# A decoder layer on eight cores: a projection of cross-attention issued one step later, and two sums of weight magnitudes given to VectorE

## The chip, the cores and the metric

The kernel runs on the 8 cores of one Trainium2 chip. The metric is the device time in microseconds of the slowest core. Each core has five engines that run their own instruction streams and meet at semaphores: TensorE (PE in the profile, its weight loads PEld), VectorE (DVE), ScalarE (ACT), GpSimd (POOL) and SyncE (SP), whose queue issues the DMAs.

## The reference

A decoder layer on x of shape (16, 256, 256), in float32:

```
x = x + self_attention(layernorm(x))            # causal, 16 heads of 64, rotary
x = x + cross_attention(layernorm(x), ctx)      # 16 heads of 16, keys and values from ctx
x = x + ffn(layernorm(x))                       # bit_linear, depthwise conv of 3 taps, silu, bit_linear

weight_quant(w): scale = 1 / clip(mean(abs(w)), 1e-5);  clip(round(w * scale), -1, 1) / scale
```

The two numbers mean(abs(w1)) and mean(abs(w2)), over 256 x 1024 weights each, are what the magnitude sums of this text are for.

## The kernel before

Each core takes two batches, b = 0 and b = 1. The work is written as software-pipelined steps: every engine has a function step(b, t) for each attention, with t = 0 to 15, and t is the head whose scores are handled. A head passes through several steps. TensorE makes the scores of two heads together in an odd step, for heads t+1 and t+2 of the numbering (scores_of_two). VectorE takes the row maxima (nmax, L1183). ScalarE takes the exponentials and their sums (exp, L1096). VectorE takes the reciprocals (L1188), GpSimd multiplies them in (L999). TensorE transposes the probabilities three steps after (L1324, T_LAG = 3), VectorE or ScalarE copies them out of PSUM (L1192, L1089, C_LAG = 4), and TensorE multiplies four heads by their values after five (L1340, V_LAG = 5). The order of the work on each engine is the order in which the code calls these pieces; nothing is reordered.

Into these steps other work is hung at numbered steps. Cross-attention of a batch needs queries, keys and values. They are projected in halves (u = 0, 1) into one PSUM bank, pj, which is pair0. The first halves are made in steps 8 to 13 of the batch before. The second half of the keys is projected in step 14 of the batch before, and the second half of the queries in step 0 of the batch itself (Q1_STEP): 12 matmuls of 128x256 by project_q, then ScalarE writes the high part q_hi (queries, L1057, Q1_HI_STEP), then VectorE the rest q_lo (L1161, Q1_LO_STEP) and the mixed keys k_mix (L1169, K1_MIX_STEP). The values are projected in step 2 (V_STEP, 12 matmuls) once q_lo has freed the bank, and ScalarE copies them out in step 4 (V_COPY_STEP, L1081), which frees it again. The scores of heads 8 to 15, issued from step 7 on, are the first to read the second halves.

All of this is the same for both batches; for b = 1 these are the steps around 141 to 154 us of the span. In steps 6 to 11 of b = 1 TensorE also runs three matmuls before each step whose results nothing reads (keep_busy in cross_attention, L1394). They write to pj, and so they wait until both batches' values have been copied out (v_done).

The feed-forward part comes after cross-attention, and its preparation is hung into the same steps. The weights w1 and w2 (1 MB each, SBUF tiles f_w_in) are loaded by SyncE. ScalarE makes four magnitude sums in b = 0 (sum_weights, L1611): two halves of 128x1024 of w1 in steps 10 and 11, two of w2 in steps 12 and 13. TensorE adds them over the partitions in step 15 (L1832), VectorE makes the means from them (mean_of_weights, L1691), and TensorE's next matmuls into that bank, the values of heads 8 to 11 of b = 0, wait for the mean. GpSimd then scales the weights (round_weights, L1576) in the first eight steps of b = 1, VectorE bounds them (L1699) and ScalarE writes the result (finish_weights, L1620).

Of the kernel before, what the change touches and what calls it, by code (L numbers as in the profile page):

```python
# [8 lines left out]
ALU = mybir.AluOpType  # L9
ACT = mybir.ActivationFunctionType  # L10
AX = mybir.AxisListType
# [815 lines left out]
def cross_attention(nc, memory, core, t, before):  # L827
# [107 lines left out]
    Q0_STEP, Q0_HI_STEP, Q0_LO_STEP = 11, 12, 13  # L935
    K1_STEP, K1_FULL_STEP, K1_SIGN_STEP = 14, 14, 14

    K1_MIX_STEP, Q1_STEP, Q1_HI_STEP, Q1_LO_STEP, V_STEP, V_COPY_STEP = 1, 0, 0, 1, 2, 4

    ctx_cols = t["ctx_t"].rearrange("(k p) (b t) -> b p k t", p=P, t=T)  # L940

# [104 lines left out]
    def scalar(act):  # L1046
        def split_xt(b):

            act.wait_ge(xt_ready.sem, xt_ready.after(b, 1))
            nc.scalar.copy(flat(xt[0][:, :, :]), pj[:, :]).then_inc(xt_hi_done.sem, 1)  # L1050

        def queries(b, u):

            act.wait_ge(q_ready.sem, q_ready.after(b, u + 1))
            for n in range(2):
                g = 2 * u + n
                last = nc.scalar.activation(q_hi[:, g, :], pj[:, T * n:T * n + T], ACT.Identity,  # L1057
                                            bias=bias_q[:, g:g + 1])
            last.then_inc(q_hi_done.sem, 1)

        def keys(b, u):

            if b == 0 and u == 0:
                act.wait_ge(consts_loaded, 80)
                wait_for_moves(act)

                nc.scalar.mul(bias_k4[:, :], bias_k[:, :], 0.25).then_inc(bias_made, 1)
                act.wait_ge(bias_made, 1)
            act.wait_ge(k_ready.sem, k_ready.after(b, u + 1))
            act.wait_ge(k_mix_done.sem, k_mix_done.after(b, 0))  # L1070
            for n in range(2):
                g = 2 * u + n
                last = nc.scalar.activation(k_full[:, u, n, :], pj[:, T * n:T * n + T], ACT.Identity,
                                            bias=bias_k4[:, g:g + 1], scale=0.25)
            last.then_inc(k_full_done.sem, 1)

        def values(b):

            act.wait_ge(v_ready.sem, v_ready.after(b, 1))
            act.wait_ge(v_cleared, 1)  # L1080
            nc.scalar.copy(v_tok[:, :, :, 0:16],  # L1081
                           pj[:, :].rearrange("p (t h c) -> p t h c", t=TT, c=16)).then_inc(v_done.sem, 1)

        def step(b, t, first, live, more):
            h = t - C_LAG
            if copied_by_scalar(b, h) and (h < 0 and not first or h >= 0 and live):
                act.wait_ge(t_ready.sem, t_ready.after(b, h + 1))
                done = pt_odd_done if h % 2 else pt_even_done
                nc.scalar.copy(prob_t[:, t_slot(b, h), :], t_bank[h % 2][:, :]).then_inc(done.sem, 1)  # L1089
            if live:  # L1090
                act.wait_ge(nmax_done.sem, nmax_done.after(b, t + 1))
                if t >= 4 or not first:
                    act.wait_ge(t_ready.sem, t_ready.after(b, t - 3))
                for q in range(TT):
                    at = slice(T * q, T * q + T)
                    last = nc.scalar.activation(prob[:, t % 4, at], s_bank(b, t)[:, at], ACT.Exp,  # L1096
                                                bias=nmax[:, t % 4, q:q + 1],
                                                accum_out=den[:, t % 4, q:q + 1])
                last.then_inc(exp_done.sem, 1)
            h = t - V_LAG  # L1100
            if h % 4 == 3 and (h < 0 and not first or h >= 0 and live):
                g = h // 4
                act.wait_ge(pv_done.sem, pv_done.after(b, g + 1))
                if b * 4 + g >= 4:

                    act.wait_ge(o_ready.sem, o_ready.after(b, g - 3))
                nc.scalar.activation(yt[0][:, g % 4, :], y_bank[:, 0:T], ACT.Identity,
                                     bias=bias_v[:, g % 4:g % 4 + 1]).then_inc(y_hi_done.sem, 1)
            if live and t == Q1_HI_STEP:
                queries(b, 1)  # L1110
            if live and t == V_COPY_STEP:
                values(b)
            if more and t == XT_HI_STEP:
                split_xt(b + 1)
            if more and t == K0_FULL_STEP:
                keys(b + 1, 0)
            if more and t == Q0_HI_STEP:
                queries(b + 1, 0)
            if more and t == K1_FULL_STEP:
                keys(b + 1, 1)  # L1120

        def start(n):

            if n == 0:
                wait_for_weights_memory(act)
            weights.split_hi(nc, act, n)

        return start, step

    def vector(dve):  # L1130
# [49 lines left out]
        def step(b, t, first, live, more):  # L1180
            if live:
                dve.wait_ge(s_ready.sem, s_ready.after(b, t + 1))
                nc.vector.tensor_reduce(nmax[:, t % 4, :], s_bank(b, t)[:, :].rearrange("p (n k) -> p n k", k=T),  # L1183
                                        axis=AX.X, op=ALU.max, negate=True).then_inc(nmax_done.sem, 1)
            if t >= 1 and live or t == 0 and not first:
                h = t - 1
                dve.wait_ge(exp_done.sem, exp_done.after(b, h + 1))
                nc.vector.reciprocal(rden[:, h % 4, :], den[:, h % 4, :]).then_inc(rden_done.sem, 1)  # L1188
            h = t - C_LAG
            if not copied_by_scalar(b, h) and (h < 0 and not first or h >= 0 and live):  # L1190
                dve.wait_ge(t_ready.sem, t_ready.after(b, h + 1))
                nc.vector.tensor_copy(prob_t[:, t_slot(b, h), :], t_bank[0][:, :]).then_inc(pt_even_done.sem, 1)  # L1192
            if live and t == Q1_LO_STEP:
                queries(b, 1)
            if live and t == K1_MIX_STEP:
                keys(b, 1)
            if more and t == XT_LO_STEP:
                split_xt(b + 1)
            if more and t == K0_MIX_STEP:
                keys(b + 1, 0)  # L1200
            if more and t == Q0_LO_STEP:
                queries(b + 1, 0)
            if more and t == STAT_STEP:
                statistics(b + 1)
            if more and t == NORM_STEP:
                normalise_x(b + 1)
            h = t - V_LAG - 1 if live else t - V_LAG
            if h % 4 == 3 and (h < 0 and not first or h >= 0 and live):
                g = h // 4
                dve.wait_ge(y_hi_done.sem, y_hi_done.after(b, g + 1))  # L1210
                nc.vector.scalar_tensor_tensor(yt[1][:, g % 4, :], y_bank[:, 0:T], bias_v[:, g % 4:g % 4 + 1],
                                               yt[0][:, g % 4, :].bitcast(f32), ALU.add,
                                               ALU.subtract).then_inc(y_lo_done.sem, 1)
            if t == V_LAG + 2 and not first:
                output(b - 1)
# [10 lines left out]
    def tensor(pe):  # L1226
# [132 lines left out]
        def step(b, t, first, live, more):  # L1359
# [5 lines left out]
            h = t - V_LAG  # L1365
# [3 lines left out]
            h = t - T_LAG  # L1369
            if h < 0 and not first or h >= 0 and live:  # L1370
                transposes(b, h, first)
            h = t - V_LAG
            if live and t == Q1_STEP:
                project_q(b, 1)
            if live and t == V_STEP:
                project_v(b)
            if more and t == XT_STEP:
                transpose_xn(b + 1)
# [36 lines left out]
def feed_forward(nc, memory, core, t, before, cross, out):  # L1415
# [5 lines left out]
    F = 1024  # L1421
# [18 lines left out]
    w_abs = sb("w_abs", [P, 2, 2])  # L1440
# [238 lines left out]
    def vector(dve):  # L1679
# [6 lines left out]
        def all_done():  # L1686
            dve.wait_ge(w_step, step[0])

        def mean_of_weights():
            dve.wait_ge(w_sum_ready, 1)  # L1690
            done(nc.vector.tensor_scalar(w_mean[:, :], sum_bank, 1.0 / (D * F), 1e-5, ALU.mult, ALU.max))  # L1691
# [120 lines left out]
        def output(b):  # L1812

            dve.wait_ge(top2_done.sem, top2_done.after(b, 1))
            for t in range(TT):
# [2 lines left out]
                                               top2[:, b, 3, t:t + 1], x2[:, b, t, :],  # L1818
                                               ALU.mult, ALU.add).then_inc(out_done.sem, 1)

        return (mean_of_weights, bound_weights, statistics, centre_x, scale_x, quantise_x, scale_h, other_taps,
                largest, scales, copy_row2, scale_act, round_act, output)

    def tensor(pe):
# [134 lines left out]
def decoder_layer(nc, t, out):  # L1959

    with ExitStack() as ctx:
# [92 lines left out]
        def _(act):  # L2054
# [15 lines left out]
            for b in range(B):  # L2070
                for h in HEADS:
# [4 lines left out]
                        sum_weights(0, 0)  # L2076
                    if b == 0 and h == 11:
                        sum_weights(0, 1)
                    if b == 0 and h == 12:
                        sum_weights(1, 0)  # L2080
                    if b == 0 and h == 13:
                        sum_weights(1, 1)
                    if b == LAST and h in (5, 7, 9, 11):
                        finish_weights(0, slice(256 * (h - 5), 256 * (h - 5) + 512))
                    if b == LAST and h == 12:
# [33 lines left out]
        def _(dve):  # L2119
            a_start, a_step = attention.vector(dve)  # L2120
            x_start, x_step = cross.vector(dve)
            (mean_of_weights, bound_weights, statistics, centre_x, scale_x, quantise_x, scale_h, other_taps,
             largest, scales, copy_row2, scale_act, round_act, output) = forward.vector(dve)
            a_start()

# [8 lines left out]
            for b in range(B):  # L2134
                for h in HEADS:
                    if b == 0 and h < attention.drain:
                        a_step(B, h, False, False, False)
                    x_step(b, h, b == 0, True, b < LAST)
                    if b == 0 and h == 15:
                        mean_of_weights()  # L2140
                    if b == LAST and h in (3, 5):
# [187 lines left out]
```

## Time and profile before

| what | us |
|---|---|
| runs of the kernel, median of 3 | 213.06 |
| lowest and highest of them | 211.94, 213.2 |
| the profiled execution, its own time | 212.2 |
| the span of its slowest core (core 1) | 210.0 |
| the spans of the other cores | 208.6 to 209.9 |

The span goes from the first to the last instruction of a core. The 2.2 us between 212.2 and 210.0 lie outside it. The TensorE clock granted was 1.000 of full speed on every core throughout.

### The profile page before, as it was taken

What the parts mean: (1) busy time and instruction counts of PE and PEld (TensorE: products, weight loads), DVE (VectorE), ACT (ScalarE), POOL (GpSimd) and SP (SyncE); (2) the same over time, 40 slices, a digit from 0 to 9 for tenths busy, and PEclk for the clock granted to TensorE, in tenths of its full rate; (3) what the DMA queues carried; (4) which work ended last, traced back from release to release, by engine and by line L of the source; (5) the groups of instructions that cost most, each with busy time, mean ns of one, the idle gap of its engine ahead of it and who ended that gap; (6) DMA issues with size and microseconds to landing.
All of it is one profiled execution on the core that took longest, in us unless ns stands there. A gap on an engine that the chain in (4) does not pass through costs nothing.

```text
span 210.0 us, 4604 instructions; the slowest of 8 cores (208.6 to 210.0 us)
## 1 busy us (share of the span) xinstructions
PE 197.6 (94%) x1520; PEld 155.3 (74%) x1520; DVE 159.4 (76%) x406; ACT 137.7 (66%) x414; POOL 128.3 (61%) x217
## 2 busy tenths in 40 slices
PE   8998999999999999999999989879999999989884
PEld 8976467765887688778778858676788876868773
DVE  2169967999789635877837698655979979799995
ACT  2102276485557856888857789996798796666660
POOL 1227487589778735845862787939699777107400
PEclk9999999999999999999999999999999999999999
DMA  5873861467113379200000039100000000000002
GB/s 158 190 254 101 228 160 41 102 182 196 26 41 89 75 144 280 56 5 0 3 0 0 3 69 291 48 2 0 3 0 3 2 0 3 0 0 2 3 0 100
DMA packets 13063, 15.01 MB, mean 71 GB/s; under 512 B 2672, under 2 KB 9584, under 8 KB 13040
## 3 DMA queue, kind: packets, MB, share of 16 engines
q1 hardware_dynamic: 12848, 14.46, 26.2%
q8 instruction: 12, 0.20, 0.4%
q10 hardware_dynamic: 192, 0.26, 0.4%
q14 instruction: 11, 0.09, 0.1%
HBM read 10.00 MB, written 0.52 MB: 50 GB/s over the span
## 4 chain that ended last, share of the span: by engine, by line
PE 69%; DVE 16%; ACT 6%; POOL 4%; issue 3%; DVEq 0%; POOLq 0%; ACTq 0%
PE turned L732 5%; PE turned L1324 5%; PE score L718 4%; PE y L748 4%; PE out_bank L638 4%; PE turned L806 4%; PE out_bank L683 4%; PE pair L683 4%; PE out_bank L640 3%; PE out_bank L639 3%; POOL x_prob L999 2%; DVE f_act_out L1801 2%; PE y L1340 2%; PE pair L718 2%; PE pair L1231 2%
## 5 line engine op out<-in xcount | busy, mean ns | idle before, releaser
L999 POOL TENSOR_SCALAR x_prob<-x_prob,x_rden 128x256 f32<-128x256 f32 x64 | 31.9, 511 | 14.0 <-DVE x_rden L1188 14.0
L383 POOL TENSOR_TENSOR s_rotated<-s_straight,s_crossed 128x512 f32<-128x512 f32 x16 | 20.9, 1304 | 16.4 <-DVE s_crossed L544 16.2
L397 POOL TENSOR_SCALAR s_prob<-s_prob,s_rden 128x128 f32<-128x128 f32 x32 | 19.9, 620 | 13.5 <-DVE s_rden L579 13.3
L1096 ACT ACTIVATE x_prob<-score,x_nmax 128x256 f32<-128x256 f32 x44 | 20.9, 492 | 4.4 <-DVE x_nmax L1183 4.4
L1324 PE MATMUL turned<-ident,x_prob 128*128 128x128 f32 x128 | 20.3, 283 | 2.0 <-ACT x_prob_t L1089 1.6
L1324 PEld LDWEIGHTS turned<-ident,x_prob 128*128 128x128 f32 x128 | 13.6, 140 | 8.0 <-POOL x_prob L999 3.2
L573 DVE TENSOR_REDUCE s_nmax<-score 128x1 f32<-128x128 f32 (+1 forms) x42 | 12.9, 347 | 5.0 <-PE score L721 4.9
L1183 DVE TENSOR_REDUCE x_nmax<-score 128x2 f32<-128x512 f32 x22 | 14.9, 679 | 1.6 <-PE pair L1308 1.6
L732 PE MATMUL turned<-ident,s_prob 128*128 128x128 f32 x96 | 15.3, 273 | 0.4 <-ACT s_prob_t L453 0.4
L399 POOL TENSOR_SCALAR s_prob<-s_prob,s_rden 128x256 f32<-128x256 f32 x32 | 15.2, 476 | 0.0
L459 ACT ACTIVATE s_prob<-score,s_nmax 128x128 f32<-128x128 f32 x21 | 7.8, 373 | 11.1 <-DVE s_nmax L573 11.1
L453 ACT COPY s_prob_t<-turned 128x384 f32<-128x384 f32 x24 | 11.6, 484 | 5.0 <-PE turned L732 5.0
L718 PE MATMUL score<-s_kq 64*128 64x128 f32 (+1 forms) x84 | 14.7, 349 | 0.1
L471 ACT ACTIVATE s_yt_hi<-y,s_bias_v 128x256 fp32r<-128x256 f32 x16 | 7.6, 477 | 10.1 <-PE y L750 9.9
L542 DVE SCALAR_TENSOR_TENSOR s_straight<-out_bank,s_bias_qk,s_tables 128x256 f32<-128x256 f32 x16 | 7.6, 478 | 7.5 <-PE out_bank L683 7.3
L732 PEld LDWEIGHTS turned<-ident,s_prob 128*128 128x128 f32 x96 | 11.4, 140 | 1.9 <-issue 1.1
L1089 ACT COPY x_prob_t<-turned 128x512 f32<-128x512 f32 x19 | 11.6, 610 | 1.5 <-PE turned L1324 1.4
L683 PE MATMUL pair<-s_xt,s_wqk 128*128 128x256 f32 x48 | 11.5, 382 | 0.7 <-DVE s_crossed L544 0.6
L1903 PE MATMUL score<-f_h,f_tap_diag 128*128 128x256 f32 x48 | 11.6, 381 | 0.0
L590 DVE SCALAR_TENSOR_TENSOR s_yt_lo<-y,s_bias_v,s_yt_hi 128x256 fp32r<-128x256 f32 x16 | 7.6, 477 | 4.2 <-ACT s_yt_hi L471 4.2
L683 PEld LDWEIGHTS pair<-s_xt,s_wqk 128*128 128x128 f32 x48 | 8.8, 190 | 2.4 <-issue 1.2
L718 PEld LDWEIGHTS score<-s_kq 64*128 64x128 f32 x84 | 8.3, 186 | 2.9 <-issue 1.3
(246 smaller groups left out, 682.9 us busy)
## 6 DMA issues: line engine op xcount, KB each, us to landing
s_kq<-s_rotated SPq DMA_DIRECT2D x60, 64.0 KB, 2.1
s_wqk<-a_w_qk SPq DMA_DIRECT2D x8, 256.0 KB, 6.0
f_w_in<-f_w SPq DMA_DIRECT2D x2, 1024.0 KB, 8.9
s_wv<-a_w_v SPq DMA_DIRECT2D x2, 512.0 KB, 7.5
x<-x SPq DMA_DIRECT2D x2, 256.0 KB, 5.5
x<-a_w_o SPq DMA_DIRECT2D x1, 512.0 KB, 7.0
s_stage<-a_w_o SPq DMA_DIRECT2D x1, 512.0 KB, 8.9
x_prob<-c_w_k SPq DMA_DIRECT2D x1, 512.0 KB, 4.9
```

The lines of the kernel that those rows point to most:

```text
L383: nc.gpsimd.tensor_tensor(rotated[:, g % 2, :, n % 2, :], straight[:, n % 2, :, :], crossed[:, n % 2, :, :], ALU.add).then_inc(rotated_don ...
L397: nc.gpsimd.tensor_scalar(pr[:, 0:P], pr[:, 0:P], rden[:, h % 4, 0:1], 1.0, ALU.mult, ALU.mult)
L399: nc.gpsimd.tensor_scalar(pr[:, P:TRI], pr[:, P:TRI], rden[:, h % 4, 1:2], 1.0, ALU.mult, ALU.mult).then_inc(prob_done.sem, 1)
L453: nc.scalar.copy(prob_t[:, h % 4, :], t_bank[h % 2][:, 0:TRI]).then_inc(pt_act_done.sem, 1)
L573: last = nc.vector.tensor_reduce(nmax[:, t % 4, q:q + 1], s_bank(b, t)[:, keys], axis=AX.X, op=ALU.max, negate=True)
L683: last = mm(bank[:, T * half:T * half + T], wqk[:, k, at], xt[b][:, k, :], start=(k == 0), stop=(k == KT - 1))
L718: mm(bank[:, at:at + keys], kq[b][r, h // 2, 1, tok], kq[b][r, h // 2, 0, 0:keys], start=(q == 0), stop=False)
L732: last = nc.tensor.transpose(t_bank[h % 2][:, P * n:P * n + P], prob[:, h % 4, P * n:P * n + P], ident[:, :])
L999: last = nc.gpsimd.tensor_scalar(pr, pr, rden[:, h % 4, q:q + 1], 1.0, ALU.mult, ALU.mult)
L1096: last = nc.scalar.activation(prob[:, t % 4, at], s_bank(b, t)[:, at], ACT.Exp, bias=nmax[:, t % 4, q:q + 1], accum_out=den[:, t % 4, q:q ...
L1183: nc.vector.tensor_reduce(nmax[:, t % 4, :], s_bank(b, t)[:, :].rearrange("p (n k) -> p n k", k=T), axis=AX.X, op=ALU.max, negate=True).th ...
L1324: last = nc.tensor.transpose(t_bank[h % 2][:, T * k + P * q:T * k + P * q + P], prob[:, h % 4, T * q + P * k:T * q + P * k + P], ident[:, :])
```

## The change

Two edits.

The six step numbers of the second halves become pairs, one number for each batch. For b = 0 they are as before. For b = 1 the query projection goes from step 0 to 1, its ScalarE part from 0 to 2, its VectorE part from 1 to 3, the mixed keys from 1 to 4, the projection of the values from 2 to 3 and the copy of the values from 4 to 5.

The two sums of w2 leave ScalarE's steps 12 and 13 of b = 0 and are made in the same steps by VectorE, each as one reduction with absolute values over 128x1024 elements.

```
-    K1_MIX_STEP, Q1_STEP, Q1_HI_STEP, Q1_LO_STEP, V_STEP, V_COPY_STEP = 1, 0, 0, 1, 2, 4
+    K1_MIX_STEP, Q1_STEP, Q1_HI_STEP, Q1_LO_STEP, V_STEP, V_COPY_STEP = (
+        (1, 4), (0, 1), (0, 2), (1, 3), (2, 3), (4, 5))
...
-            if live and t == Q1_STEP:
+            if live and t == Q1_STEP[b]:
                 project_q(b, 1)
-            if live and t == V_STEP:
+            if live and t == V_STEP[b]:
                 project_v(b)
...
+        def sum_weights(n, half):
+
+            dve.wait_ge(weights_loaded[n], 16)
+            nc.vector.tensor_reduce(w_abs[:, half, n:n + 1], flat(w_in[n][:, :, :])[:, F * half:F * half + F],
+                                    axis=AX.X, op=ALU.add, apply_absolute_value=True).then_inc(w_abs_done, 1)
...
-                    if b == 0 and h == 12:
-                        sum_weights(1, 0)
-                    if b == 0 and h == 13:
-                        sum_weights(1, 1)
...
                     x_step(b, h, b == 0, True, b < LAST)
+                    if b == 0 and 12 <= h < 14:
+                        sum_weights(1, h - 12)
```

The first place is VectorE at steps 12 to 14 of b = 0 in cross-attention. x_nmax are the row maxima of heads 13 and 14, f_w2_in the second weights, f_w_abs their sums. Before:

```order
L1192 COPY x_prob_t<-turned0 128x512 [waits x_t_ready]
L1183 TENSOR_REDUCE x_nmax<-score0 128x2 [waits x_s_ready]
L1188 RECIPROCAL x_rden<-x_den 128x2 [waits x_exp_done]
L1161 SCALAR_TENSOR_TENSOR x_q_lo<-pair0,x_bias_q,x_q_hi 128x256 [waits x_q_hi_done]
L1161 SCALAR_TENSOR_TENSOR x_q_lo<-pair0,x_bias_q,x_q_hi 128x256
L1211 SCALAR_TENSOR_TENSOR x_yt_lo<-y,x_bias_v,x_yt_hi 128x256 [waits x_y_hi_done]
L1183 TENSOR_REDUCE x_nmax<-pair1 128x2 [waits x_s_ready]
```

and after:

```order
L1193 COPY x_prob_t<-turned0 128x512 [waits x_t_ready]
L1693 TENSOR_REDUCE f_w_abs<-f_w2_in 128x1 [waits f_w2_loaded]
L1184 TENSOR_REDUCE x_nmax<-score0 128x2 [waits x_s_ready]
L1189 RECIPROCAL x_rden<-x_den 128x2 [waits x_exp_done]
L1162 SCALAR_TENSOR_TENSOR x_q_lo<-pair0,x_bias_q,x_q_hi 128x256 [waits x_q_hi_done]
L1162 SCALAR_TENSOR_TENSOR x_q_lo<-pair0,x_bias_q,x_q_hi 128x256
L1212 SCALAR_TENSOR_TENSOR x_yt_lo<-y,x_bias_v,x_yt_hi 128x256 [waits x_y_hi_done]
L1693 TENSOR_REDUCE f_w_abs<-f_w2_in 128x1 [waits f_w2_loaded]
L1184 TENSOR_REDUCE x_nmax<-pair1 128x2 [waits x_s_ready]
```

Each of the two maxima now stands behind a sum; on ScalarE the two sums are gone.

The second place is ScalarE at steps 4 and 5 of b = 1: x_yt_hi closes heads 12 to 15 of b = 0, x_v_tok is the copy of the values, x_prob_t<-turned1 the copy of head 1, and the two rows on score1 the exponentials of head 5. Before:

```order
L1107 ACTIVATE x_yt_hi<-y,x_bias_v 128x256 [waits x_pv_done]
L1081 COPY x_v_tok<-pair0 128x32x16 [waits x_v_cleared,x_v_ready]
L1089 COPY x_prob_t<-turned1 128x512 [waits x_t_ready]
L1096 ACTIVATE x_prob,x_den<-score1,x_nmax 128x256 [waits x_t_ready,x_nmax_done]
L1096 ACTIVATE x_prob,x_den<-score1,x_nmax 128x256
L1620 ACTIVATE f_w1_q<-f_w1_in,f_minus_round 128x512 [waits f_w1_bounded,f_consts_made]
```

and after:

```order
L1108 ACTIVATE x_yt_hi<-y,x_bias_v 128x256 [waits x_pv_done]
L1090 COPY x_prob_t<-turned1 128x512 [waits x_t_ready]
L1097 ACTIVATE x_prob,x_den<-score1,x_nmax 128x256 [waits x_t_ready,x_nmax_done]
L1097 ACTIVATE x_prob,x_den<-score1,x_nmax 128x256
L1082 COPY x_v_tok<-pair0 128x32x16 [waits x_v_cleared,x_v_ready]
L1621 ACTIVATE f_w1_q<-f_w1_in,f_minus_round 128x512 [waits f_w1_bounded,f_consts_made]
```

The copy of the values has moved behind the copy of head 1 and the exponentials of head 5.

The third place is TensorE after the changed steps 3 to 6 of b = 1 (of each group of matmuls only the piece that waits and its neighbours matter): the last matmuls of the value projection, the values of heads 12 to 15, the transposes of head 1.

```order
L1232 MATMUL pair0<-x_wv_hi,x_ctx_hi 128x256
L1233 MATMUL pair0<-x_wv_lo,x_ctx_hi 128x256
L1234 MATMUL pair0<-x_wv_hi,x_ctx_lo 128x256
L1341 MATMUL y<-x_prob_t,x_v_tok 32x256 [waits x_y_lo_done,x_pt_odd_done,x_pt_even_done]
L1341 MATMUL y<-x_prob_t,x_v_tok 32x256 x7
L1325 MATMUL turned1<-ident,x_prob 128x128 [waits x_pt_odd_done,x_prob_done]
L1325 MATMUL turned1<-ident,x_prob 128x128 x3
```

Before, at that place:

```order
L1324 MATMUL turned0<-ident,x_prob 128x128 [waits x_pt_even_done,x_prob_done]
L1324 MATMUL turned0<-ident,x_prob 128x128 x3
L1340 MATMUL y<-x_prob_t,x_v_tok 32x256 [waits x_y_lo_done,x_pt_odd_done,x_pt_even_done]
L1340 MATMUL y<-x_prob_t,x_v_tok 32x256 x7
L1324 MATMUL turned1<-ident,x_prob 128x128 [waits x_pt_odd_done,x_prob_done]
```

The value projection has come to stand right ahead of the values of heads 12 to 15; it stood ahead of the scores of heads 4 and 5. Likewise the query projection now stands behind the scores of heads 2 and 3 and the transposes of head 14, where it stood ahead of them. TensorE issues the same instructions as before, in this other order.

## Rows read from the trace of the kernel before

**Rows 1.** The page's head.
```profile
span 210.0 us, 4604 instructions; the slowest of 8 cores (208.6 to 210.0 us)
```

**Rows 2.** Chain that ended last, 126 to 180 us: start us, us, what.
```profile
146.34 0.88 DVE x_q_lo L1161 x2
```

**Rows 3.** Windows: length, busy us of PE, PEld, DVE, ACT, POOL; clock, DMA share, GB/s.
```profile
154.90:168.00 13.10, 13.08 (x132) 10.85 (x133) 11.69 (x35) 11.42 (x37) 11.57 (x22) 1.00 0.01 2
```

**Rows 4.** VectorE's timeline: start us, us, instruction, [idle before <-releaser].
```profile
133.55 0.68 DVE L1183 TENSOR_REDUCE x_nmax<-score 128x2 f32<-128x512 f32 x1
...
136.72 0.47 DVE L1211 SCALAR_TENSOR_TENSOR x_yt_lo<-y,x_bias_v,x_yt_hi 128x256 fp32r<-128x256 f32 x1
137.11 0.68 DVE L1183 TENSOR_REDUCE x_nmax<-pair 128x2 f32<-128x512 f32 x1
...
142.12 0.16 DVE L1691 TENSOR_SCALAR f_w_mean<-y 128x2 f32<-128x2 f32 x1 [1.65 <-PE y L1832]
```

**Rows 5.** VectorE by line and shape: count | busy us, mean ns | idle before.
```profile
L573 DVE TENSOR_REDUCE s_nmax<-score 128x1 f32<-128x256 f32 x21 | 8.7, 413 | 0.0
L573 DVE TENSOR_REDUCE s_nmax<-score 128x1 f32<-128x128 f32 x21 | 5.9, 281 | 5.0 <-PE score L721 4.9
L1699 DVE TENSOR_SCALAR f_w_in<-f_w_in 128x1024 f32<-128x1024 f32 x4 | 3.0, 747 | 0.2 <-POOL f_w_in L1576 0.2
L69 DVE TENSOR_TENSOR s_wo_lo<-x,s_wo_hi 128x1024 fp32r<-128x1024 f32 x1 | 1.9, 1931 | 0.0
L1720 DVE TENSOR_REDUCE f_top<-f_centred 128x2 f32<-128x512 f32 x2 | 1.4, 685 | 0.1
```

**Rows 6.** ScalarE's timeline.
```profile
139.17 0.56 ACT L1096 ACTIVATE x_prob<-pair,x_nmax 128x256 f32<-128x256 f32 x1
...
143.10 0.48 ACT L1096 ACTIVATE x_prob<-score,x_nmax 128x256 f32<-128x256 f32 x1 [0.69 <-DVE x_nmax L1183]
...
148.90 0.47 ACT L1096 ACTIVATE x_prob<-score,x_nmax 128x256 f32<-128x256 f32 x1 [1.20 <-DVE x_nmax L1183]
...
152.74 0.59 ACT L1081 COPY x_v_tok<-pair 128x512 f32<-128x512 f32 x1
153.21 0.62 ACT L1089 COPY x_prob_t<-turned 128x512 f32<-128x512 f32 x1
153.68 0.51 ACT L1096 ACTIVATE x_prob<-score,x_nmax 128x256 f32<-128x256 f32 x1
...
154.59 0.76 ACT L1620 ACTIVATE f_w_q<-f_w_in,f_minus_round 128x512 bf16<-128x512 f32 x1
```

**Rows 7.** TensorE's timeline.
```profile
137.54 0.63 PE L1324 MATMUL turned<-ident,x_prob 128*128 128x128 f32 x4 [1.37 <-ACT x_prob_t L1089]
...
140.42 0.35 PE L1306 MATMUL score<-x_k_mix,x_q_hi 32*128 32x256 f32 x1
...
143.33 0.66 PE L1324 MATMUL turned<-ident,x_prob 128*128 128x128 f32 x4
...
146.93 0.63 PE L1324 MATMUL turned<-ident,x_prob 128*128 128x128 f32 x4 [0.24 <-ACT x_prob_t L1089]
...
149.97 0.38 PE L1306 MATMUL pair<-x_k_mix,x_q_hi 32*128 32x256 f32 x1 [0.31 <-ACT x_prob L1096]
...
151.23 1.07 PE L1340 MATMUL y<-x_prob_t,x_v_tok 128*32 128x256 f32 x16
152.23 0.66 PE L1324 MATMUL turned<-ident,x_prob 128*128 128x128 f32 x4
...
153.97 0.83 PE L1394 MATMUL pair<-ident 128*128 128x128 f32 x6
154.92 0.66 PE L1324 MATMUL turned<-ident,x_prob 128*128 128x128 f32 x4
```

**Rows 8.** The tile f_w_in: its DMA issues, and the time to landing.
```profile
L1539 SPq DMA_DIRECT2D f_w_in<-f_w x2: 431/449/467, 122.1 to 122.6; - x2
...
DMA to landing us min/median/max: 7.5/8.9/10.3
```

More of the change, by code:

```diff
@@ L1108, in step @@
                                      bias=bias_v[:, g % 4:g % 4 + 1]).then_inc(y_hi_done.sem, 1)
-            if live and t == Q1_HI_STEP:
+            if live and t == Q1_HI_STEP[b]:
                 queries(b, 1)
-            if live and t == V_COPY_STEP:
+            if live and t == V_COPY_STEP[b]:
                 values(b)
@@ L1192, in step @@
                 nc.vector.tensor_copy(prob_t[:, t_slot(b, h), :], t_bank[0][:, :]).then_inc(pt_even_done.sem, 1)
-            if live and t == Q1_LO_STEP:
+            if live and t == Q1_LO_STEP[b]:
                 queries(b, 1)
-            if live and t == K1_MIX_STEP:
+            if live and t == K1_MIX_STEP[b]:
                 keys(b, 1)
@@ L1819, in output @@
                                                ALU.mult, ALU.add).then_inc(out_done.sem, 1)
-        return (mean_of_weights, bound_weights, statistics, centre_x, scale_x, quantise_x, scale_h, other_taps,
+        return (sum_weights, mean_of_weights, bound_weights, statistics, centre_x, scale_x, quantise_x, scale_h, other_taps,
                 largest, scales, copy_row2, scale_act, round_act, output)
@@ L2121, in _ @@
             x_start, x_step = cross.vector(dve)
-            (mean_of_weights, bound_weights, statistics, centre_x, scale_x, quantise_x, scale_h, other_taps,
+            (sum_weights, mean_of_weights, bound_weights, statistics, centre_x, scale_x, quantise_x, scale_h, other_taps,
              largest, scales, copy_row2, scale_act, round_act, output) = forward.vector(dve)
```

## The prediction

> **What bounds the kernel now.** I read three views in this order. The page's head gives 210.0 us on the slowest core [rows 1]; the profiled execution's own time was 212.2, so 2.2 us lie around the span. The chain that ended last says what to look at: at the place that the first edit touches it leaves TensorE, waits for ScalarE's q_hi and runs through VectorE's q_lo at 146.34 [rows 2]. The windows then show what follows: from 154.9 to 168 us TensorE is busy 13.08 of 13.10 us [rows 3]. There it is the bound, partly by its own fillers, the keep_busy matmuls. So time saved ahead of 154.9 reaches the end only if TensorE itself enters that stretch earlier, and the row to forecast is its transposes of head 3 at 154.92 [rows 7]. Further on the same instructions stand in the same order; I let the shift found there run to the end.
>
> TensorE's waits ahead of it are small: 1.37 us for ScalarE's copy at 137.54, then 0.24 at 146.93 and 0.31 at 149.97 [rows 7]. The large waits of 142 to 149 us are on the other engines, as ScalarE's 1.20 at 148.90 [rows 6]. That limits what the reordering can give: at most 0.24 + 0.31 = 0.55 us, beside what comes from the sums.
>
> **The sums.** ScalarE loses two sums of 1.04 us each, start to start; its copy of head 9, and with it the 1.37 us wait, come about 1 us earlier. VectorE gains two reductions over 1024 elements. None of this shape is in the trace. A reduction grows from 281 to 413 ns between 128 and 256 elements, 0.132 us for 128 more, and one of 512 elements out of SBUF takes 685 ns [rows 5]; four times 0.132 on top give 1.21 us. The nearest rows on either side of that are a bound of the weights over 1024 elements at 0.75 us and a subtraction over 1024 elements with two SBUF inputs at 1.93 [rows 5]. I take 1.21, since the 512-element row is the same operation from the same memory, and keep both ends. As records on VectorE overlap by some 0.08 (136.72 + 0.47 against 137.11 [rows 4]), the next instruction moves by 1.13.
>
> The first sum delays the maxima of head 13 from 133.55 to 134.68. ScalarE comes to that head's exponentials only at 136.2 (137.22 less 1.04), so this is hidden. The second sum stands after x_yt_lo, whose input still comes at its old time, and ahead of the maxima of head 14: they start at 137.11 + 1.13 = 138.24 and end at 138.92 [rows 4]. ScalarE, by then idle, starts the exponentials at 138.96; before, full, it started them at 139.17. From such an idle start to TensorE's scores it takes 149.97 - 148.90 = 1.07 us [rows 6, 7]. So TensorE's scores of heads 0 and 1 start at 140.03 in place of 140.42: **-0.4 us**. Of 1 us taken from ScalarE the wait on VectorE keeps 0.6. What hung behind these scores (the addition of the sums, the mean at 142.12 for which VectorE waited 1.65 us, the values behind it) follows them by the same 0.4 [rows 4].
>
> **The reordering.** It adds and removes no instruction, no DMA and no queue entry; no DMA waits for any moved step. Ahead of the query projection TensorE now has the scores of heads 2 and 3, which wait for the exponentials of head 0. Those started at 143.10, from idle: now 142.7, and the scores can start 1.07 later, at 143.77. TensorE ends the transposes of head 13 at 143.33 + 0.66 - 0.4 = 143.59 [rows 6, 7]. A new wait: **+0.2**. Behind it the two old waits go, **-0.55**: the copy of head 13 runs during the scores, the exponentials of head 2 (their maxima no longer behind q_lo and k_mix) end near 146.6, some 1.2 us ahead of the scores of heads 4 and 5, and q_lo ends near 148.5 against a value projection at about 148.8. TensorE therefore comes to the keep_busy matmuls at 153.97 - 0.4 + 0.2 - 0.55 = 153.22.
>
> There a second wait appears, which the trace of before shows no time for. These matmuls write the bank that the value copy frees. That copy stood behind x_yt_hi at 152.74 and was done at 153.33, 0.6 us early. Now it stands behind the copy of head 1 and the exponentials of head 5, and those stand behind the values of heads 12 to 15 and the transposes of head 1, which have the value projection ahead of them. The values of 12 to 15 start 153.97 - 151.23 = 2.74 before TensorE reaches the fillers: 150.48. Transposes of head 1: 1.00 later, done 0.66 after, 152.14 [rows 7]. ScalarE: copy 0.47 (153.21 to 153.68), exponentials 0.91 (153.68 to 154.59), value copy 0.59 [rows 6]: 152.14 + 1.97 = 154.11. With a hand-over of 0.03 the fillers start at 154.14, 0.17 later than before, and TensorE waits 0.9 for them. Behind the waiting matmul are the transposes of head 3, the output product and all scores from head 8 on. The fillers' record is 0.83 long, so the transposes of head 3 start at 154.9 to 155.0; before, 154.92, held there for 0.1 by GpSimd's normalised head 3, which is now ready. **Sum at that row: 0.0** (153.22 + 0.9 + 0.83 against 154.92). ScalarE is earlier there than before and its exponentials of head 6 hold nothing up.
>
> **A rule beside a row.** While VectorE reduces, GpSimd multiplies probabilities, and the 1.93 us row shows what VectorE's work on 1024 elements can cost in company [rows 5]. The Trainium skill, SBUF — State Buffer, section "Who interferes with whom", says that VectorE and GpSimd share a port pair which an instruction with two SBUF inputs can have to wait for, and that a reduction on this chip never uses it. By that rule the 1.93 row, a subtraction of two SBUF tiles, says nothing about the sums; the 685 ns row, a mean of two of which one ran beside GpSimd's multiplications, agrees with the rule. The sum would stay at 1.21 and the slow rival below would fall away.
>
> **The rivals.** The first: *the value copy does not hold TensorE*. For it speaks that 0.17 us is the difference of two long sums, and that the copy needs no data from head 5; against it, that the code puts it behind head 5's exponentials, which cannot start before head 1 is transposed. Then TensorE keeps 0.2 + 0.55 less: 153.97 - 153.22 = 0.75 earlier at the fillers, and 0.1 more where GpSimd held it: -0.85, which gives 211.35 on the profile's scale.
>
> The second, on the other side: *GpSimd slows VectorE's sums*. Place: steps 12 and 13 of the first batch, where the maxima of head 14 stand behind the second sum. At 1.93 each, the first ends at 135.4, the maxima of head 13 at 136.0, q_lo starts at 136.05 in place of 135.92 and the second sum at 137.24; the maxima of head 14 end at 139.75. That is 0.83 later than in my forecast, and everything behind moves with it: +0.83, or 213.0. It costs anything at all from a sum of about 1.25 us on, so the point is close; that it costs 0.8 needs GpSimd's company in both.
>
> The third: *the change does not get its data in time*. VectorE reads w2 from 133.55, ScalarE read it 2.2 us later. The transfer was issued at 122.6 and landed within 10.3: 132.9 [rows 8]. Only 0.65 us are left. A landing 1.5 us later would move the maxima of head 13 by 0.85 more, to 136.2 at their end, about where ScalarE needs them: nothing to +0.2, 212.3.
>
> **How the numbers follow.** My forecast, the gain of 0.95 us spent on two new waits, has 60 in 100, with its own range of -0.4 to +0.4. The value copy in time: 20. The slowed sums: 10. Weights late: 5. The last 5 are for what I can't name. On the profile's scale the forecast is 212.2. The three runs shown have a median of 213.06 and reach down to 211.94; the profiled execution lies 0.86 below their median. I put the predicted time at 212.8, between the two, as a change of 0.0 moves neither. The range takes the costs' ends on both sides: a sum at 0.75 gives 0.46 more, with the copy in time -1.3; the slowed sums +0.8. With the runs' own spread that is 211.3 to 214.1. A measurement of this kernel can tell about 1% from no change, 2.1 us. No case here reaches it by its own terms; for the unnamed ones and the spread I leave 0.08 on either side.
>
> **What would show each step.** Right: VectorE's two reductions near 1.2 us; the exponentials of head 14 start when their maxima end, near 138.95; the scores of heads 2 and 3 come ahead of the query projection after a wait of 0.2 for ScalarE; no waits of 0.24 and 0.31 behind; then a wait of 0.7 to 1 us at the first keep_busy matmuls, released by ScalarE's copy of the values; the transposes of head 3 within 0.4 of 154.92. Wrong: no wait at the fillers and that row below 154.3; reductions above 1.4 us; a VectorE wait for a DMA at 133.5; or a new wait behind 154.9, where I let the shift run on unchanged.

## The result, and the profile after

The changed kernel is slower: a median of 214.68 us over 20 runs against 212.81 over 20 runs of the kernel before, and a ratio of 1.0052 with a 95% interval of 1.0029 to 1.0075. That lies beyond the noise, and 214.68 lies above the range of 211.3 to 214.1. Four executions of the changed kernel, with two or more cores at a mean clock of about 0.86, and one of the kernel before took 230 us and more; the counts below leave such executions out, and the ratios leave out also those over 1.5% above their kernel's fastest, here the profiled one at 216.11.

The head of its page:

```profile
span 213.9 us, 4602 instructions; the slowest of 8 cores (209.3 to 213.9 us)
```

The first thing to read after is the view of the cores, not the chain. The columns are the span and the mean granted TensorE clock:

```profile
core 0: 213.9 us, clock 0.983
core 1: 209.3 us, clock 1.000
core 2: 210.1 us, clock 1.000
core 3: 209.9 us, clock 1.000
...
core 6: 212.5 us, clock 0.984
core 7: 211.8 us, clock 0.984
```

Before, the slowest core took 210.0 us [rows 1] and no core was under a clock of 1.000. Now five cores lie between 209.3 and 210.1, and three with a lower clock at 211.8 to 213.9. These are two different questions: what did the change do on a core that kept its clock, and why do some lose it?

**A core that kept its clock.** Core 2 is one of them. Its timeline of TensorE, the answer to [rows 7]:

```profile
136.61 0.63 PE L1325 MATMUL turned<-ident,x_prob 128*128 128x128 f32 x4 [0.34 <-ACT x_prob_t L1090]
...
140.22 0.35 PE L1307 MATMUL score<-x_k_mix,x_q_hi 32*128 32x256 f32 x1 [0.80 <-ACT x_prob L1097]
...
142.13 1.07 PE L1341 MATMUL y<-x_prob_t,x_v_tok 128*32 128x256 f32 x16 [0.25 <-DVE f_w_mean L1698]
143.14 0.66 PE L1325 MATMUL turned<-ident,x_prob 128*128 128x128 f32 x4
143.98 0.39 PE L1307 MATMUL score<-x_k_mix,x_q_hi 32*128 32x256 f32 x2 [0.18 <-ACT x_prob L1097]
...
150.51 1.07 PE L1341 MATMUL y<-x_prob_t,x_v_tok 128*32 128x256 f32 x16
151.51 0.66 PE L1325 MATMUL turned<-ident,x_prob 128*128 128x128 f32 x4
...
154.40 0.94 PE L1395 MATMUL pair<-ident 128*128 128x128 f32 x6 [0.97 <-ACT x_v_tok L1082]
155.17 0.60 PE L1325 MATMUL turned<-ident,x_prob 128*128 128x128 f32 x4
```

The two new waits are there, 0.18 ahead of the scores of heads 2 and 3 and 0.97 at the fillers. The old 1.37 us wait has become 0.34 and 0.80. VectorE's and ScalarE's timelines of the same core, for [rows 4] and [rows 6]:

```profile
133.65 1.21 DVE L1693 TENSOR_REDUCE f_w_abs<-f_w_in 128x1 f32<-128x1024 f32 x1
134.78 0.68 DVE L1184 TENSOR_REDUCE x_nmax<-score 128x2 f32<-128x512 f32 x1
...
137.21 1.21 DVE L1693 TENSOR_REDUCE f_w_abs<-f_w_in 128x1 f32<-128x1024 f32 x1
138.34 0.68 DVE L1184 TENSOR_REDUCE x_nmax<-pair 128x2 f32<-128x512 f32 x1
```

```profile
139.05 0.47 ACT L1097 ACTIVATE x_prob<-pair,x_nmax 128x256 f32<-128x256 f32 x1 [1.66 <-DVE x_nmax L1184]
...
153.76 0.58 ACT L1082 COPY x_v_tok<-pair 128x512 f32<-128x512 f32 x1
```

A sum takes 1.21 us, without a wait for the DMA, and the maxima stand 1.13 behind its start. During the first sum GpSimd (the last busy figure ahead of the clock) worked all the time, during the second not at all:

```profile
133.65:134.86 1.21, 1.04 (x16) 0.42 (x4) 1.21 (x3) 1.21 (x7) 1.21 (x3) 1.00 0.00 0
137.21:138.42 1.21, 1.21 (x12) 1.21 (x11) 1.21 (x3) 0.18 (x2) 0.00 (x0) 1.00 0.02 7
```

In the window of [rows 3] core 2 has TensorE busy for all of it:

```profile
154.90:168.00 13.10, 13.10 (x135) 10.87 (x134) 11.40 (x33) 11.50 (x38) 10.67 (x21) 1.00 0.01 1
```

Since cores start at different times, I measure from the start of the scores of heads 14 and 15 of the first batch, on every core (us; from TensorE's timelines and the spans):

| | scores 0, 1 | transposes of head 3 | end of span |
|---|---|---|---|
| before, 8 cores | 5.56 to 5.58 | 20.06 to 20.10 | 75.05 to 75.18 |
| after, 5 cores at clock 1.0 | 5.26 to 5.28 | 20.16 to 20.51 | 75.05 to 75.38 |
| after, core 0 | 5.27 | 21.36 | 76.25 |
| after, cores 6 and 7 | 5.27 | 22.82, 22.85 | 77.74, 78.09 |

On cores that kept their clock next to nothing was won or lost. The loss is on the other three, and it comes ahead of the transposes of head 3, but for 0.3 us on core 7.

**A core that lost it.** Core 6 by windows: length, busy us of PE, PEld, DVE, ACT and POOL, then the clock. Before:

```profile
134.00:138.00 4.00, 2.62 (x25) 2.28 (x22) 2.80 (x7) 4.00 (x12) 2.30 (x7) 1.00 0.02 4
138.00:142.00 4.00, 3.64 (x41) 2.70 (x39) 1.72 (x7) 3.30 (x13) 2.46 (x6) 1.00 0.01 2
142.00:144.00 2.00, 2.00 (x20) 1.89 (x16) 1.10 (x3) 1.19 (x5) 2.00 (x5) 1.00 0.00 0
```

and after:

```profile
138.00:142.00 4.00, 2.96 (x31) 2.56 (x33) 2.39 (x8) 3.13 (x11) 2.11 (x5) 1.00 0.00 0
142.00:144.00 2.00, 2.00 (x20) 1.08 (x20) 2.00 (x6) 1.30 (x6) 2.00 (x6) 0.65 0.00 0
144.00:146.00 2.00, 2.00 (x13) 1.51 (x12) 0.97 (x3) 1.62 (x6) 2.00 (x6) 0.50 0.00 0
146.00:148.00 2.00, 2.00 (x11) 2.00 (x10) 1.65 (x5) 1.02 (x4) 2.00 (x5) 0.50 0.04 8
148.00:150.00 2.00, 2.00 (x14) 2.00 (x13) 0.00 (x0) 0.87 (x3) 2.00 (x5) 0.64 0.00 0
```

Soon after 142 the granted clock falls to 0.50, the 1.2 GHz level, and it is back at 2.4 GHz before 150. TensorE had been busy 2.96 of the 4 us ahead of the fall, against 3.64 before. That share alone does not tell a core that falls: before, with the old wait in it, the stretch from 134 to 138 had only 2.62 and no fall behind it, and core 2 of the changed kernel, at the same place of its work, was busy for as little as core 6 and kept its clock:

```profile
138.18:142.18 4.00, 2.95 (x31) 2.56 (x32) 2.39 (x8) 3.13 (x11) 2.11 (x5) 1.00 0.00 0
```

Core 6's timeline shows the same waits as on core 2, and then instructions that take longer:

```profile
136.43 0.63 PE L1325 MATMUL turned<-ident,x_prob 128*128 128x128 f32 x4 [0.33 <-ACT x_prob_t L1090]
...
140.03 0.35 PE L1307 MATMUL score<-x_k_mix,x_q_hi 32*128 32x256 f32 x1 [0.79 <-ACT x_prob L1097]
...
143.22 1.12 PE L1325 MATMUL turned<-ident,x_prob 128*128 128x128 f32 x4
```

Four transposes take 1.12 us in place of 0.66. Core 0 was at the low clock from 145 to 149, cores 6 and 7 from 141 or 142 to 149 or 150; the long ones cost 2.6 to 3.0 us, the short one 1.1 to 1.2. (Core 0 had also been low at 25 to 29 us, far ahead of the change.) The Trainium skill, TensorE: Matmul & The Clock Gate, section "Part 1: The HAM clock gate", says that a gate lets the array run at 2.4 GHz while it is busy and at 1.2 when it has not been, and that the moment at which the clock rises differs from run to run of one kernel. The trace agrees on the two levels, 0.50 and 1.00. Whether the clock falls differs here too: of eight cores with one program three fell, with TensorE busy 2.96 of the 4 us ahead on core 6 and no wait there longer than 0.79 us.

Over all 16 executions of the changed kernel that count here, this one among them, 47 of 128 cores had a mean clock under 0.995. The 12 executions with a core at 0.984 or less took 213.8 to 216.1 us; the other four, three of them with cores at 0.99, took 212.2 to 213.0. A short fall is often hidden, since the cores' spans differ by over 1 us without it; the long ones, or two short ones on a core, set the time.

### The profile page after: what moved, and what is told of

Same layout as the page of the kernel before. It is cut to its first block, busy times and chain, and to the rows that moved or that the text cites. A ratio compares the mean times of both kernels' runs of the same rounds, so it can differ in the third digit from the quotient of the medians.

```text
span 213.9 us, 4602 instructions; the slowest of 8 cores (209.3 to 213.9 us)
## 1 busy us (share of the span) xinstructions
PE 199.2 (93%) x1520; PEld 156.0 (73%) x1520; DVE 161.5 (75%) x408; ACT 136.4 (64%) x410; POOL 128.7 (60%) x217
## 4 chain that ended last, share of the span: by engine, by line
PE 66%; DVE 14%; DMA 7%; ACT 6%; issue 2%; POOL 2%; SPq 1%; ACTq 1%; DVEq 0%; POOLq 0%
PE turned L1325 5%; PE turned L732 5%; PE y L748 4%; PE score L718 4%; PE out_bank L638 4%; DMA s_tables<-rope 4%; PE y L1341 3%; PE out_bank L640 3%; PE out_bank L639 3%; DMA s_kq<-s_rotated 3%; ACT x_prob L1097 3%; PE pair L683 3%; DVE f_act_out L1808 2%; PE out_bank L700 2%; PE pair L718 2%
## 5 line engine op out<-in xcount | busy, mean ns | idle before, releaser
L1097 ACT ACTIVATE x_prob<-pair,x_nmax 128x256 f32<-128x256 f32 x20 | 9.4, 485 | 3.5 <-DVE x_nmax L1184 3.5
L1307 PE MATMUL score<-x_k_mix,x_q_hi 32*128 32x256 f32 x44 | 10.2, 340 | 0.8 <-ACT x_prob L1097 0.8
```

## The experiments

My theory A: the loss is the clock, which falls on some cores near 142 us behind waits that the moved sums make. The rivals: B, it comes from the reordering and its wait for the value copy, the clock being chance; and C, falls are as frequent in every kernel.

Two counts are used. In a profiled execution, how many of its eight cores were at the low clock somewhere between 136 and 150 us. And over all compared executions of a kernel, the share of cores whose mean clock was under 0.995; this counts a lower clock anywhere in the span, of whatever level. Kernels of one group ran on one chip, beside runs of the kernel before.

### First group

The first kernel, sums only:

```
-        (1, 4), (0, 1), (0, 2), (1, 3), (2, 3), (4, 5))
+        (1, 1), (0, 0), (0, 0), (1, 1), (2, 2), (4, 4))
```

> The changed kernel with all six step numbers of the second batch as before; only the two sums of the second weights stand on VectorE. Theory A (the loss is TensorE's clock: on about a third of the cores it falls to half at about 142 us, behind waits of 0.34, 0.79 and 0.25 us that the moved sums make): these waits are all here, so such falls appear in some of the cores, undisturbed cores are 0.3 us shorter than before from the scores of heads 14 and 15 to the end (74.8 in place of 75.1), and the ratio to before is 1.002 to 1.005. Rival B (the loss comes from the reordering and its wait for the value copy, the clock is chance): no more falls than before, ratio 0.998.

The second, steps only: VectorE's sums of w2 removed and these lines put back on ScalarE.

```
+                    if b == 0 and h == 12:
+                        sum_weights(1, 0)
+                    if b == 0 and h == 13:
+                        sum_weights(1, 1)
```

> The changed kernel with the two sums back on ScalarE; only the six step numbers of the second batch are changed. Theory A: no falls of the clock near 142 us beyond those of before; undisturbed cores 0.3 us longer than before (75.4), since the wait for the value copy remains and the gain of the sums is gone; ratio 1.001 to 1.002. Rival B: the loss is here, ratio 1.004 to 1.006.

The third fills the wait; two of the three rounds of transposes are work whose results are written over:

```
-            for q in range(TT):
+            for q in [n for _ in range(3 if b == 0 and h == 11 else 1) for n in range(TT)]:
```

> The changed kernel, with TensorE's four transposes of head 11 of the first batch issued three times over (the same values written again, 0.9 us of work), which fills the 0.8 us wait before the scores of heads 0 and 1 and moves nothing else. Theory A: the falls near 142 us are gone or rare, the wait of 0.79 is 0 to 0.1, undisturbed cores stay at 75.1, ratio 0.999 to 1.001. Rival B: ratio 1.004 to 1.006 as in the changed kernel.

The fourth puts the value copy back:

```
-        (1, 4), (0, 1), (0, 2), (1, 3), (2, 3), (4, 5))
+        (1, 4), (0, 1), (0, 2), (1, 3), (2, 3), (4, 4))
```

> The changed kernel with the copy of the values of the second batch back in step 4, ahead of the copy of head 1. Both theories: the wait of 0.97 us at the fillers is gone and the transposes of head 3 come 0.85 us earlier; undisturbed cores 74.3 from the scores of heads 14 and 15 to the end. Theory A: the falls near 142 us stay, ratio 0.999 to 1.002. Rival B: ratio 0.995 to 0.997.

| kernel | ratio (interval) | fell at 136 to 150 | kept the clock: to head 3 / to the end |
|---|---|---|---|
| sums only | 0.9986 (0.9955, 1.0017) | 1 of 8 | 19.77 to 19.83 / 74.8 to 75.0 |
| steps only | 1.0032 (0.9997, 1.0067) | 1 of 8 | 20.47 to 20.86 / 75.3 to 75.7 |
| filled wait | 0.9982 (0.9949, 1.0015) | 0 of 8 | 20.17 to 20.56 / 75.0 to 75.4 |
| copy at step 4 | 0.9994 (0.9966, 1.0023) | 3 of 8 | 18.98 to 19.21 / 74.4 to 74.7 |

The distances on the cores that kept their clock came within 0.4 us of what was expected; the falls did not decide. On this chip 97 of 280 cores of the kernel before were under 0.995 too (median 214.26), and the traces show a second kind of loss, on two or four cores of each profiled execution: a granted clock of 0.81, not 0.50, for 5 or 15 us, between 17 and 33 us of the span. Core 0 of sums only:

```profile
18.00:32.00 14.00, 13.64 (x53) 8.04 (x52) 10.58 (x27) 6.48 (x19) 8.92 (x11) 0.81 0.78 171
```

That is noise ahead of the changed place, the share under 0.995 counts it, and the intervals span 0.006. The filled wait spoke for A: 0 cores against 3 with the copy at step 4, and an interval that ends below the 1.004 of rival B. The ratio of sums only spoke against A, which had 1.002 to 1.005. That of steps only, 1.0032, lies between A's 1.002 and B's 1.004.

The fourth kernel shows a limit that I had not seen. Its core 0, TensorE:

```profile
152.63 0.83 PE L1395 MATMUL pair<-ident 128*128 128x128 f32 x6
153.30 0.60 PE L1325 MATMUL turned<-ident,x_prob 128*128 128x128 f32 x4
...
155.67 0.38 PE L1307 MATMUL score<-x_k_mix,x_q_hi 32*128 32x256 f32 x2 [0.39 <-ACT x_prob L1097]
```

The wait at the fillers is gone and head 3 is 1.2 us earlier than in the changed kernel, but the next scores wait 0.39 us for ScalarE's exponentials, and in all 0.5 to 0.6 us are given back: 54.9 us from there to the end have become 55.5.

### Second group

The kernel before and the changed kernel as they are, the wait doubled, and both repairs together (the edits of the third and fourth kernel). The doubling is a second, unused sum on VectorE:

```
+            if half == 1:
+                nc.vector.tensor_reduce(w_again[:, :], flat(w_in[n][:, :, :])[:, F * half:F * half + F],
+                                        axis=AX.X, op=ALU.add, apply_absolute_value=True)
```

> The kernel before, unchanged, on the same chip as the next three. Theory A (the loss is the clock, which falls on some cores at about 142 us behind the waits that the changed kernel has there): no core, or at most one of the eight, falls between 136 and 150 us; falls near 17 to 33 us, ahead of the changed place, can be there as in any of these kernels. Ratio 1.000 within 0.003. Rival C (falls at 142 us are as frequent in every kernel): two or three cores of eight fall.

> The changed kernel, unchanged. Theory A: two to four of the eight cores fall to half the clock between 140 and 150 us; undisturbed cores take 75.05 to 75.4 us from the scores of heads 14 and 15 to the end, disturbed ones 1 to 3 us more; ratio 1.003 to 1.007. Rival C: as many falls as in the kernel before, ratio 1.000.

> The changed kernel with VectorE's second sum followed by the same sum once more into a tile of its own, so that the maxima of head 14 start 1.13 us later and TensorE's wait before the scores of heads 0 and 1 grows from 0.8 to 1.9 us. Theory A: at least half of the cores fall near 142 us, and the time is more than 1.1 us over the changed kernel's: undisturbed 76.2, disturbed 78 and more, ratio 1.010 to 1.016. Rival C: only the 1.1 us, falls as before, ratio 1.005 to 1.009 by the undisturbed cores.

> The changed kernel with both repairs: the transposes of head 11 three times over (the 0.8 us wait filled) and the copy of the second batch's values in step 4. Theory A: no falls near 142 us, undisturbed cores 74.4 to 74.7 us, ratio 0.993 to 0.997, the first of these kernels that is faster than before. Rival C: falls as in the changed kernel, ratio about 1.000.

| kernel | ratio (interval) | fell at 136 to 150 | cores under 0.995, all executions |
|---|---|---|---|
| before, again | 0.9995 (0.9971, 1.0020) | 1 of 8 | 5 of 80 |
| changed, again | 1.0054 (1.0027, 1.0082) | 3 of 8 (and one at 154) | 27 of 56 |
| sum twice | 1.0183 (1.0131, 1.0236) | 8 of 8 | 24 of 24 |
| filled, copy at 4 | 0.9958 (0.9932, 0.9985) | 0 of 8 | 0 of 48 |

This chip was quiet, 5 of the 112 cores of the kernel before that the four were compared with fell, and the picture is plain. With the wait of 0.8 us about half of the cores fall, with one of 1.9 us all of them (in only three executions), with a filled one none. Rival C is out. The one fallen core of the kernel before fell at 137 us, right behind its own wait of 1.37 us, and lost 1.3 us: that wait can do it too, only seldom. The kernel with the sum twice, core 1's wait and the view of the cores:

```profile
140.66 0.35 PE L1307 MATMUL score<-x_k_mix,x_q_hi 32*128 32x256 f32 x1 [1.92 <-ACT x_prob L1097]
```

```profile
core 1: 214.5 us, clock 0.976
core 2: 214.5 us, clock 0.974
...
core 5: 211.9 us, clock 0.990
```

The added wait is 1.13 us; the time rose over the changed kernel's by 0.0129 of 212.6, or 2.7 us. The clock took more than the wait. The ratio of 1.0183 is above my expectation of 1.010 to 1.016, though its interval reaches down to 1.0131.

The changed kernel run again shows that the wait at the fillers can do it as well, on one core of sixteen. Core 6, TensorE and then windows:

```profile
154.43 1.41 PE L1395 MATMUL pair<-ident 128*128 128x128 f32 x6 [1.07 <-ACT x_v_tok L1082]
```

```profile
150.00:154.00 4.00, 3.21 (x35) 1.88 (x33) 4.00 (x9) 2.98 (x11) 4.00 (x7) 1.00 0.00 0
154.00:158.00 4.00, 3.57 (x18) 3.57 (x19) 1.58 (x5) 3.66 (x11) 4.00 (x8) 0.59 0.00 0
```

### Third group

Which edit makes the falls was still open, so the kernels of single edits ran again, with a new one: the second sum one step later, behind the maxima of head 14, and the value copy at step 4.

```
-                    if b == 0 and 12 <= h < 14:
-                        sum_weights(1, h - 12)
+                    if b == 0 and h in (12, 14):
+                        sum_weights(1, (h - 12) // 2)
```

> Only the two sums on VectorE, all steps as before, once more, since the first run met a chip on which the kernel before itself fell early in the span. Theory A in its first form (the moved sums' waits at 136 to 142 us alone make the falls): three or four of eight cores fall near 142 us, over 0.3 of the cores in all runs. Theory A2 (it takes both: the waits, and behind them the query projection moved away, so that a stretch of many small pieces follows them): at most one or two of eight, the share of fallen cores within 0.1 of the kernel before. Undisturbed cores 74.9 us from the scores of heads 14 and 15 to the end.

> Only the steps of the second batch changed, the sums on ScalarE, once more. Both forms of theory A: at most one or two of eight cores fall, and near 138 us, behind the old wait of 1.37 us, or near 154 us behind the wait for the value copy; undisturbed 75.4 to 75.7 us, ratio 1.001 to 1.003.

> The changed kernel with the transposes of head 11 three times over, once more. Theory A: no falls near 142 us, the share of fallen cores no more than 0.1 above the kernel before on this chip; undisturbed 75.1 us; ratio 0.998 to 1.001, so 0.5% under the changed kernel.

> The changed kernel with VectorE's second sum one step later, behind the maxima of head 14, and the copy of the second batch's values in step 4: the wait of 0.8 us goes without filler work. The scores of heads 0 and 1 come 4.5 us after those of heads 14 and 15 (5.27 in the changed kernel), undisturbed cores take 73.6 to 73.9 us to the end, no falls near 142 us by theory A, ratio 0.990 to 0.994: faster than both kernels. Rival C (falls are independent of these waits): falls as in the changed kernel, ratio 0.996 to 0.999.

| kernel | ratio (interval) | fell at 136 to 150 | cores under 0.995 | under 0.9865 |
|---|---|---|---|---|
| sums only | 1.0022 (1.0005, 1.0038) | 4 of 8 | 44 of 96 | 0 |
| steps only | 1.0020 (0.9999, 1.0041) | 0 of 8 | 3 of 96 | 0 |
| filled wait | 1.0013 (0.9987, 1.0038) | 0 of 8 | 3 of 96 | 0 |
| late sum, copy at 4 | 0.9904 (0.9885, 0.9923) | 0 of 8 | 0 of 48 | 0 |

Of the kernel before, 7 of 216 cores fell here. So the moved sums alone make the falls, and the reordering alone does not. A2 is refuted: it gave sums only at most two of eight. Sums only, core 0, TensorE and windows:

```profile
139.05 0.35 PE L1307 MATMUL score<-x_k_mix,x_q_hi 32*128 32x256 f32 x1 [0.80 <-ACT x_prob L1097]
```

```profile
141.00:145.00 4.00, 4.00 (x29) 3.02 (x30) 2.02 (x6) 1.41 (x6) 4.00 (x10) 0.57 0.00 0
145.00:149.00 4.00, 3.77 (x35) 3.28 (x34) 2.48 (x6) 2.24 (x7) 0.96 (x2) 1.00 0.02 4
```

But they cost little by themselves, 1.0022, and the reordering makes them worse. A core under 0.9865 has spent more than 5.7 us at the low clock in all; here no kernel has one, and of the changed kernel's cores 12 of 56 in the second group and 25 of 128 in its first executions were that low. With the sums alone every fall is over by 145 or 146 and costs 1.5 us (76.3 to 76.4 against 74.9 to the end). In the changed kernel's two profiled executions six cores fell between 141 and 150 us: three were back within 3.4 us, at 1.1 to 1.3 us of time, and three stayed low until 149 or 150, at 2.6 to 3.0.

The filled kernel, core 1: twelve transposes, and no wait ahead of the scores, which start 5.27 us after those of heads 14 and 15 as in the changed kernel.

```profile
135.15 1.50 PE L1325 MATMUL turned<-ident,x_prob 128*128 128x128 f32 x12 [0.34 <-ACT x_prob_t L1090]
138.76 0.35 PE L1307 MATMUL score<-x_k_mix,x_q_hi 32*128 32x256 f32 x1
```

Neither these scores nor head 3 start earlier than in the changed kernel; only TensorE's idle time is gone, and with it the falls. On this chip sums only had 44 of 96, and with the reordering and the filler added it was 3 of 96, as many as with the reordering alone. That is why I call the cause shown, though the changed kernel itself did not run on this chip.

The last kernel is the fastest: a median of 210.39 us over six executions against 212.3 of the kernel before on the same chip. Core 0, VectorE and TensorE:

```profile
137.11 0.68 DVE L1184 TENSOR_REDUCE x_nmax<-pair 128x2 f32<-128x512 f32 x1
...
138.37 1.21 DVE L1693 TENSOR_REDUCE f_w_abs<-f_w_in 128x1 f32<-128x1024 f32 x1
```

```profile
139.25 0.38 PE L1307 MATMUL score<-x_k_mix,x_q_hi 32*128 32x256 f32 x1
...
143.01 0.39 PE L1307 MATMUL score<-x_k_mix,x_q_hi 32*128 32x256 f32 x2 [0.18 <-ACT x_prob L1097]
...
152.28 0.83 PE L1395 MATMUL pair<-ident 128*128 128x128 f32 x6
```

The maxima of head 14 are back at 137.11, their old time, while both sums stay off ScalarE; the scores of heads 0 and 1 start 4.40 us after those of heads 14 and 15 without a wait, and all cores take 73.3 to 73.5 us to the end, 1.7 less than before. Two edits share this: with the copy at step 4 and the wait filled (second group) the cores took 74.3 to 74.7, so the later sum is worth about 1.1 us of it and the copy the rest.

## Why the prediction was wrong, point by point

- **What bounds the kernel.** Right for a core at full clock: TensorE's entry into the filler stretch sets the end. From head 3's transposes to the end it was 54.87 to 54.93 us against 54.98 to 55.11.
- **The sums.** Right: 1.21 us each, the maxima of head 14 moved by 1.13, and TensorE's scores 0.3 us earlier where I gave 0.4. The rule of the Trainium skill that was weighed, SBUF — State Buffer, "Who interferes with whom", held: the first sum, beside GpSimd's work, took 1.21 us, and so did the second, beside which GpSimd did nothing. The weights were there in time.
- **The reordering.** Right: new waits of 0.18 (given 0.2) and 0.97 (given 0.9), the old 0.24 and 0.31 gone, head 3's transposes 0.1 to 0.4 us late where I gave 0.0. None of the three rivals came true.
- **How the numbers follow.** This step failed. I wrote that a change of 0.0 moves neither the profiled time nor the median, which takes a wait to cost its own length. I had read the clock of 1.000 as a property of the kernel. The runs showed that it hung on where TensorE's waits lie: before, the 1.37 us came in one piece at 136 to 137.5 with 4.5 us of unbroken work behind it, then 0.25 behind the sums' four short matmuls, and 5 of 80 or 7 of 216 cores fell; now 0.34, 0.80, the same 0.25 and 0.18 follow each other within 8 us, and 47 of 128 or 27 of 56 cores fall. Between 136 and 144 us these waits come to 1.57 us in place of 1.62. My sum counted them by their length alone; that part of it was right, and it was the wrong quantity.
- **From one core to the metric.** I carried the shift of one core to the median. But the metric takes the slowest of eight: with 27 of 56 cores fallen, each of the 7 executions had at least one at a mean of 0.984, where a long fall costs 2.6 to 3.0 us. Of the kernel before 4 of 14 executions had a fallen core, none of them that low.
- **The range.** Its upper end held the runs' own spread and a slowed sum. It had no term for the clock; the 5 in 100 that I left unnamed was this. Without the executions of 230 us and more the medians are 213.99 and 212.74: a value inside the range, but only because the range was kept wide for other costs, and the 1.2 us between them were forecast as 0.0.

What stays open: why about half of the falls last twice as long with the reordering. The query projection's twelve matmuls come about 1.5 us later there, behind small pieces and the 0.18 us wait; no kernel moved them alone with the sums in place. Open too is why the old wait of 1.37 us provoked so few falls: that it came in one piece, or with unbroken work behind it, is my reading, and no run kept the length and changed only that.

## What to carry to other kernels

Read every core's clock before and after, and compare spans core by core from an event ahead of the change: cores that kept their clock tell what the reordering is worth, the others what it provokes. Before you take work from an engine that TensorE waits for, list TensorE's waits by place and not by sum; here one wait of 1.37 us turned into several close ones, with the reordering behind them, cost more than it saved, as the slowest of eight cores is the metric. Work handed to another engine belongs behind the instruction that TensorE waits for there: with the second sum one step later, and the value copy at its old step, the change was worth 1% in place of costing 0.5%.

## What the runs showed of the hardware

- Whether the clock falls is not decided by the program alone: core 6 was busy 2.96 of the 4 us ahead and was granted 1.2 GHz for most of 142 to 150 us; core 2 was busy 2.95 of 4 us at the same place and kept 2.4 GHz. Four transposes then took 1.12 us in place of 0.66.
- The number of fallen cores rose with the wait at this place: 0 of 48 with none, 27 of 56 at 0.8 us, 24 of 24 at 1.9 us, in kernels run on one chip.
- Chips differ: of the kernel before, 97 of 280 cores were under 0.995 on one chip, 5 of 112 and 7 of 216 on two others. In the profiles of the four kernels run on the first, two or four cores ran at 0.81 of the clock for 5 or 15 us between 17 and 33 us.
